# Attention inside a fused macaron block: transposed scores of both pairs of heads together, value products in four runs, turns and the inversion of sums moved within a group

**Profile.** How to read it: one execution, slowest core, us unless ns; L and a number is a source line. 1 busy time by engine, 2 the same in 40 slices (tenths; PEclk the granted TensorE clock), 3 DMA queues, 4 the chain that set the end, 5 groups by cost and what they waited for, 6 DMA issues and landing times.

```text
span 636.1 us, 8534 instructions; the slowest of 8 cores (634.4 to 636.1 us)
## 1 busy us (share of the span) xinstructions
PE 581.1 (91%) x3251; PEld 454.3 (71%) x3251; DVE 497.0 (78%) x845; ACT 421.3 (66%) x437; POOL 107.1 (17%) x105
## 2 busy tenths in 40 slices
PE   0497999999999999997997959999999899999998
PEld 0375777877778888876785725454467899997886
DVE  5999999999995999989755799889557655555543
ACT  6679999999976999953266846666741444443340
POOL 0000000000000000005158545566740000000000
PEclk9998999999999999998897977999999999999999
DMA  8963445455477665437325031112161655555641
GB/s 250 319 227 103 161 177 203 172 179 196 166 226 228 233 198 213 184 147 209 100 63 135 18 132 35 34 36 67 35 179 48 190 167 166 165 166 166 193 137 67
DMA packets 30841, 96.85 MB, mean 152 GB/s; under 512 B 4160, under 2 KB 5312, under 8 KB 30448
## 3 DMA queue, kind: packets, MB, share of 16 engines
q1 hardware_dynamic: 30384, 95.74, 45.8%
q0 software_dynamic: 416, 0.56, 0.4%
HBM read 70.07 MB, written 26.21 MB: 151 GB/s over the span
## 4 chain that ended last, share of the span: by engine, by line
PE 64%; ACT 20%; DVE 12%; issue 2%; DMA 1%; POOL 0%; SPq 0%; DVEq 0%; ACTq 0%
ACT f_wf L716 17%; PE f_ps L994 15%; PE f_ps L1348 10%; PE f_ps L1375 10%; PE f_ps L471 5%; PE at_po L1760 4%; PE f_ps L1018 3%; PE at_pst L1740 3%; PE at_psc L1774 3%; PE at_psc L1717 2%; DVE at_cm L1629 2%; ACT qkv_qa L330 1%; DMA f_wf<-codes 1%; PE f_ps L982 1%; PE f_ps L984 1%
## 5 line engine op out<-in xcount | busy, mean ns | idle before, releaser
L716 ACT ACTIVATE f_wf<-f_wf 128x2048 f32<-128x2048 f32 (+1 forms) x144 | 244.3, 1763 | 10.2 <-DVE f_wf L839 9.2
L994 PE MATMUL f_ps<-f_xt,f_hilo 128*128 128x512 f32 x528 | 125.6, 394 | 4.2 <-DVE f_hilo L871 4.2
L1018 PE MATMUL f_ps<-f_hilo,f_ht 128*128 128x512 f32 x528 | 123.1, 394 | 0.4 <-DVE f_hilo L871 0.4
L994 PEld LDWEIGHTS f_ps<-f_xt,f_hilo 128*128 128x128 f32 x528 | 100.2, 190 | 28.3 <-DVE f_hilo L871 4.6
L1018 PEld LDWEIGHTS f_ps<-f_hilo,f_ht 128*128 128x128 f32 x528 | 100.3, 191 | 22.3 <-DVE f_hilo L871 0.8
L1200 DVE TENSOR_TENSOR f_hilo<-f_wf,f_hilo 128x1024 fp32r<-128x1024 f32 x44 | 53.9, 1226 | 41.2 <-ACT f_hilo L1297 41.1
L1297 ACT ACTIVATE f_hilo<-f_wf 128x1024 fp32r<-128x1024 f32 x44 | 46.4, 1056 | 34.0 <-PE f_ps L1375 31.5
L1348 PE MATMUL f_ps<-f_xt,f_hilo 128*128 128x256 f32 x528 | 66.6, 282 | 0.0
L1348 PEld LDWEIGHTS f_ps<-f_xt,f_hilo 128*128 128x128 f32 x528 | 64.7, 188 | 0.2
L1375 PE MATMUL f_ps<-f_hilo,f_ht 128*128 128x512 f32 x264 | 62.2, 395 | 0.0
L374 POOL TENSOR_TENSOR qkv_wt<-qkv_wnat,qkv_wt 128x1024 fp32r<-128x1024 f32 x4 | 9.8, 2474 | 290.8 <-ACT qkv_wt L308 290.8
(11 more groups left out here) (171 smaller groups left out, 784.9 us busy)
## 6 DMA issues: line engine op xcount, KB each, us to landing
f_wf<-codes SPq DMA_DIRECT2D x44, 512.0 KB, 4.6
weights<-f_wf SPq DMA_DIRECT2D x44, 512.0 KB, 2.6
f_wf<-weights SPq DMA_DIRECT2D x44, 512.0 KB, 3.5
qkv_wnat<-w_qkv SPq DMA_DIRECT2D x12, 512.0 KB, 4.5
at_wnat<-w_o SPq DMA_DIRECT2D x8, 512.0 KB, 3.5
f_under_h<-x SPq DMA_DIRECT2D x4, 512.0 KB, 9.0
f_under_x<-x SPq DMA_DIRECT2D x1, 2048.0 KB, 11.5
x<-f_under_x SPq DMA_DIRECT2D x8, 256.0 KB, 3.4
```

The costliest lines, as they stand in the source:

```text
L716: act.activation(chunk(i), chunk(i), ACT.Prelu, scale=scale, bias=bias, alpha=alpha).then_inc(s_chain, 1)
L994: pe.matmul(out, w[wi][:, k, :], xt[:, xi, k, :], start=(k == 0 and wi == 0 and xi == 0), stop=False)
L1018: ins = pe.matmul(ps[:, OUT_BANKS[h][t], :], ht[:, hi, j, t * P:(t + 1) * P], w[wi][:, jj, :], start=(j == 0 and hi == 0 and wi == 0), sto ...
```

**Old kernel.**

| what | value |
|---|---|
| times of three runs | 637.72, 653.9 and 656.32 us |
| the profiled execution's own time | 637.84 us |
| its span, slowest core | 636.1 us |
| TensorE matmul busy | 581.1 us, 91% |
| VectorE busy | 497.0 us, 78% |
| ScalarE busy | 421.3 us, 66% |
| GpSimd busy | 107.1 us, 17% |
| granted TensorE clock, mean over the eight cores | 0.967 to 0.978 |
| share of the chain that ended last | PE 64%, ACT 20%, DVE 12% |
| value products (line 1760) | x448, 31.3 us busy |
| transposed scores (line 1740) | x64, 29.2 us busy in attention |
| exponentials (line 1579) | x64, 33.9 us busy, mean 543 ns |

**Reference program.**

```python
# x is 4 x 512 x 1024, fp32
x = x + 0.5 * ffn(layernorm(x), ...)
x = x + attn(layernorm(x), wq, wk, wv, wo)
x = x + 0.5 * ffn(layernorm(x), ...)

# attn: 32 query heads of 32 channels, 8 key/value heads, each shared by 4 query heads
q, k = rope(hidden @ wq.T), rope(hidden @ wk.T)
v = hidden @ wv.T
scores = q @ k.T / sqrt(32)
masked = where(causal, scores, NEG)
chunk_max = masked.reshape(..., n_chunks, 16).max(-1)
topk_idx = top_k(chunk_max, 8)                 # the 8 best chunks of 16 keys, per query and head
allowed = causal & (in_topk_chunk | k_pos < 128 | k_pos > q_pos - 128)
attn = softmax(where(allowed, scores, NEG))
out = (attn @ v) @ wo.T
```

**Change tried.** The order of a group is rewritten: both pairs of a key block are scored back to back, value products come in four runs of two blocks each instead of six single ones and one double one, and each turn stands after a run of value products. On VectorE the inversion of the sums moves to between the two row tiles and one group later; on GpSimd the division and two other operations change places.

```diff
--- before.py
+++ after.py
@@ -1455,9 +1455,8 @@
 
 
 
-    ORDER = [(SCORE, 0), (EXP, 3, 0), (EXP, 3, 1), (TURN, 1), (VALUE, 0, 0), (EXP, 2, 0), (VALUE, 1, 0), (EXP, 2, 1),
-             (VALUE, 2, 0), (EXP, 1, 0), (VALUE, 3, 0), (SCORE, 1), (EXP, 1, 1), (VALUE, 0, 1), (EXP, 0, 0), (VALUE, 1, 1),
-             (TURN, 0), (EXP, 0, 1), (VALUE, 2, 1), (VALUE, 3, 1)]
+    ORDER = [(SCORE, 0), (EXP, 3), (VALUE, 0, 0), (VALUE, 1, 0), (EXP, 2), (VALUE, 2, 0), (VALUE, 3, 0), (TURN, 1),
+             (SCORE, 1), (EXP, 1), (VALUE, 0, 1), (VALUE, 1, 1), (EXP, 0), (VALUE, 2, 1), (VALUE, 3, 1), (TURN, 0)]
     AHEAD = {0: 1, 1: 2}
     WB = 2
     HALVES = D // 512
@@ -1540,8 +1539,6 @@
         for t in reversed(range(OT)):
             edge_penalty(0, t)
         for G in range(N):
-            if G >= 2:
-                divide(G - 2)
             if G < N - 1:
                 edge_penalty(G + 1, 1)
             for j in reversed(range(FIRST, QT)):
@@ -1550,11 +1547,13 @@
                 square = prob[:, G % 2, :, AT[j]:AT[j] + P]
                 pool.affine_select(out=square, in_=square, pattern=[[0, GROUP], [1, P]], compare_op=ALU.is_ge,
                                    fill=0.0, base=0, channel_multiplier=-1).then_inc(s_dg, 1)
+            if G >= 2:
+                divide(G - 2)
             if G < N - 1:
                 edge_penalty(G + 1, 0)
+            w_lo(G)
             if G >= 2:
                 o_lo(G - 2)
-            w_lo(G)
         for G in range(N - 2, N):
             divide(G)
             o_lo(G)
@@ -1598,10 +1597,11 @@
         for G in range(N):
             for kind, *at in ORDER:
                 if kind == EXP:
-                    exp(G, *at)
+                    exp(G, *at, 0)
+                    exp(G, *at, 1)
                 if kind == TURN and G < N - 1:
                     place(G + 1, *at)
-                if kind == EXP and at == [2, 1]:
+                if kind == EXP and at == [2]:
                     w_hi(G)
                 if kind == TURN and at == [0] and G >= 2:
                     o_hi(G - 2)
@@ -1659,11 +1659,13 @@
         rows(0, 0)
         rows(1, 1)
         for G in range(N):
-            for t in range(OT):
-                if G + AHEAD[t] < N:
-                    rows(G + AHEAD[t], t)
-            if G >= 1:
-                invert(G - 1)
+            if G + AHEAD[0] < N:
+                rows(G + AHEAD[0], 0)
+            if G >= 2:
+                invert(G - 2)
+            if G + AHEAD[1] < N:
+                rows(G + AHEAD[1], 1)
+        invert(N - 2)
         invert(N - 1)
 
         def add_x(t, half):
@@ -1728,23 +1730,26 @@
                 ins = pe.transpose(pa[:, h, :], added[:, t, h, :], identf)
             ins.then_inc(s_pa, 1)
 
-        def score_t(G, j, pair):
-            n = EXPS * G + GROUP // 2 * (QT - 1 - j) + pair
-            if pair == 0:
-
-                pe.wait_ge(s_qa, OT * G + WIDE[j] // P)
-            after(pe, s_p, n - 1)
+        def score_t(G, j):
+            first = EXPS * G + GROUP // 2 * (QT - 1 - j)
+
+            pe.wait_ge(s_qa, OT * G + WIDE[j] // P)
             edged = 1 <= j <= 2
-            if edged and pair == 0:
+            if edged:
                 pe.wait_ge(s_edge, nth(G, j - 1) + 1)
-            ins = pe.matmul(pst[:, pair, :].rearrange("p (h n) -> p h n", h=2)[:, :, 0:WIDE[j]], ka[:, G, j * P:(j + 1) * P],
-                            qa[:, G, 2 * pair:2 * pair + 2, FROM[j]:OWN], start=True, stop=not edged)
+            for pair in range(2):
+                after(pe, s_p, first + pair - 1)
+                ins = pe.matmul(pst[:, pair, :].rearrange("p (h n) -> p h n", h=2)[:, :, 0:WIDE[j]], ka[:, G, j * P:(j + 1) * P],
+                                qa[:, G, 2 * pair:2 * pair + 2, FROM[j]:OWN], start=True, stop=not edged)
+                if not edged:
+                    ins.then_inc(s_st, 1)
             if edged:
-                for h in (2 * pair, 2 * pair + 1):
+                for h in range(GROUP):
                     at = h % 2 * OWN
-                    ins = pe.matmul(pst[:, pair, at + (j - 1) * P:at + j * P], edgepen[:, G % 2, j - 1, h, :], identb[:],
+                    ins = pe.matmul(pst[:, h // 2, at + (j - 1) * P:at + j * P], edgepen[:, G % 2, j - 1, h, :], identb[:],
                                     start=False, stop=h % 2 == 1)
-            ins.then_inc(s_st, 1)
+                    if h % 2 == 1:
+                        ins.then_inc(s_st, 1)
 
         def value(G, j, sums):
             if j == 0 and not sums:
```

**Estimate beforehand.** TensorE was taken to bound steady attention groups, until VectorE binds at about 9.7 us. Five groups saving about 1.0 us each, and the last two about as much each, make 7 us off 637.8 us: 631 us, range 627 to 649 us.

**Outcome.** The kernel needs nearly the same time, 0.45% less.

The changed kernel takes 635.3 us where the kernel before takes 638.2 us, a ratio of 0.9955 with a 95% interval of 0.9937 to 0.9973. That is 2.9 us where 7 us were forecast. (Every kernel of this study also has executions in which one die is granted a lower clock and which take 8 us or more longer; the times given are of the others, if nothing else is said.) The profiled execution took 634.81 us with a span of 633.0 us.

The account below looks back on a forecast made before the run.

Parts of the forecast that it names:

- The price of switching on TensorE: Steady attention groups: leaving value runs costs 0.15 us, entering about 0.11 us; fewer switches cut TensorE's group from 10.70 to about 9.6 us.
- VectorE's work does not change, and with its small gaps it needs about 9.7 us: Attention groups: VectorE's work stays the same, about 9.7 us a group, so VectorE becomes the bound in five groups.
- five groups, which were to save 5 us: Attention's five groups in which VectorE becomes the bound: each was to save about 1.0 us.
- held back a little: Last two attention groups: TensorE delayed a little by exponentials coming in twos and the copy of finished values; no separate size.
- The last two groups: End of attention: with little or no VectorE work, each saves about as much as the other groups, about 1.0 us.
- The way to a slower kernel: Attention: TensorE stalls on paired exponentials or the copy, four times 0.4 us a group, giving about 642 us; slower by over 2%: 0.04.

**Why the forecast of 7 us became 2.9 us.**

**The main cause.** In attention the new order lets TensorE do a group in 9.6 us, but in the changed kernel two things hold it above that, and each hides the other. First, ScalarE's copy of the finished values now stands behind the placing of the turned penalties and the rounding of divided values, so that TensorE waits 0.54 us in a group and a group takes 10.22 us. Second, VectorE's group became 11.0 us long, because a 0.17 us negation now falls into GpSimd's 2.37 us subtraction of weights and lasts 1.36 us. Groups 1 to 5 together took 51.28 us. With GpSimd's subtraction moved out of the way alone they took 50.72 us, with the copy moved forward alone 51.21 us, with both 48.20 us. The third part is group 6, the last but one, since the groups are counted from 0: TensorE stood for 1.97 us before the last group's values, since the inversion, now behind other work of VectorE, brings the division and so the copy late. With both edits, and the division kept ahead of GpSimd's subtraction in the last two groups, group 6 fell from 9.79 to 8.00 us, and attention up to the output products took 77.36 us, against 82.09 us in the changed kernel and 85.11 us before.

**The price of switching on TensorE was right.** Leaving value products was put at 0.15 us, entering them at 0.11 us, one changeover less for pairs scored together at 0.11 us, 1.1 us for a group in all, from 10.70 to about 9.6 us. With both holds removed the group took 9.62 us, and all of it was TensorE's work. The page "TensorEngine Tiling (Array Packing)" of the Trainium skill, section "Key Properties", states that changing the tiling mode drains TensorE. The trace agrees as far as it goes: runs of half a block, one, one and a half and two blocks of value products, whose stationary tiles are 32 columns wide, took 0.36, 0.57, 0.78 and 1.00 us, about 0.15 us above 0.42 us a block however long the run.

**The step that failed: "VectorE's work does not change, and with its small gaps it needs about 9.7 us".** Its instructions did not change; their neighbours did. In the changed kernel one negation in each group lasts 1.36 instead of 0.17 us, and VectorE needs 11.0 us. With both edits it came to 9.81 us where nothing collided (423.83 to 433.64 us, from one negation to the next), close to the forecast. The forecast read VectorE's busy time of a group as a constant, while the change moved GpSimd's operations against VectorE's. So five groups, which were to save 5 us, saved 2.2 us: in the changed kernel the copy set the pace of groups 2 to 4, and VectorE that of group 5 (10.84 us).

**The term that was mis-sized: TensorE "held back a little" by the copy.** It was 0.54 us in a group, half of what the order saves, and in the forecast it was given to the last two groups only. The chain is short: TensorE ends its values, makes the turn (0.41 us), and comes back for the next values after 1.07 us of scores and 0.41 us of transposed scores. ScalarE meanwhile waits for the turn, places it (0.59 us), rounds (0.42 us) and only then copies (0.60 us). Before, the turn stood ahead of the last values, and only an exponential stood between them and the copy.

**The last two groups.** They were to save about 1 us each. Group 6 lost 0.97 us (8.82 to 9.79 us) and group 7 saved 0.67 us. What the forecast left out on the other side is the start. Up to the first value run 1.11 us was saved; a wait of the kernel before, for a turn whose input VectorE had not finished, is gone:

```profile
394.92 0.65 PE L1728 MATMUL at_pa<-qkv_ident,at_added 128*128 128x128 f32 x4 [0.96 <-DVE at_added L1647]
```

Part of this saving is luck: on two other cores of the changed kernel, where TensorE's clock rose later, the same stretch took 12.05 instead of 11.48 us. The sum of the parts is 1.11 + 2.21 - 0.97 + 0.67 = 3.02 us, which is the difference of the spans (3.1 us) but for 0.1 us.

**The way to a slower kernel** that was named, stalls of four times 0.4 us in a group for pairs of exponentials, did not come about in the changed kernel: from group 1 on the longest such wait was 0.26 us, in group 6, where TensorE has no score tiles to make ahead, and the copy stalled it once in a group, by 0.54 us. The danger lay elsewhere: with TensorE's and ScalarE's new order alone, and VectorE and GpSimd as before, the kernel took 640.2 us against 638.3 us before. GpSimd's subtraction then met a VectorE operation with two inputs, which lasted 2.41 instead of 0.22 us, and one group took 14.03 us, 3.8 us over the others; part of that was spent at the lower clock behind the wait. So the moves on VectorE and GpSimd were worth about 5 us to the new order, and still left another collision behind. Which of these moves is needed for it was not tried one by one.

With both holds removed 3.0 us were won up to the output products, but only 1.5 us at the end of the kernel. For the two profiled executions, whose spans differ by only 0.5 us (633.0 and 632.5 us), the traces show where the rest is. The output products took 28.33 us in place of 27.70 us, of which 0.33 us is a new wait for divided values. And the slowest core came to the measured stretch of attention at 384.66 us in place of 382.85 us, ahead of anything that the edits touch; over the eight cores this point lay between 379.59 and 382.85 us in the changed kernel and between 380.48 and 384.66 us in this one. So a gain in attention is read from the stretches of the timeline, and one execution's total can hide 1.8 us of it. What stays open is why cores arrive so far apart. With the division kept early in the last two groups as well, 4.7 us were won up to the output products, and its one execution was also 4.7 us below the changed kernel; with a single execution that agreement may be chance.

**What to carry to other kernels.**

Before a queue is reordered, lay the timelines of VectorE and GpSimd side by side: busy time of VectorE is no constant when GpSimd's long operations move against its short ones, and here operations of 0.17 and 0.22 us came to last 1.36 and 2.41 us. When the bound engine is made faster, list for each of its waits how much slack the wait's whole chain has, with the queue order of the engines in it; here the saving was 1.1 us a group, and a copy two places too far back took 0.54 us of it. When two edits each give nothing, try them together before both are dropped: here they gave 0.6 and 0.1 us alone, and 3.1 us together over the same five groups.

**What the runs showed of the hardware.**

- Short VectorE operations were held by a GpSimd operation that had begun, to its end: a scalar product on four elements in each row lasted 1.36 us in place of 0.17 us beside a 2.37 us subtraction, and an operation with two inputs on 64 elements 2.41 us in place of 0.22 us, having begun 0.05 us behind one. Held were the scalar product and the operations with two inputs. The reduction over one element (0.16 us), the match and replace operations (0.17 us), the long reductions out of PSUM (1.75 us for two of them) and the inversion (1.75 us) kept their times where they began beside such a subtraction.
- GpSimd's masking of the diagonal holds VectorE too: with the subtraction moved, the negation of the narrow row tile lasted 0.46 us, from 426.07 to 426.53 us, and GpSimd's masking beside it ended at 426.50 us.
- In the kernel with the new order of TensorE and ScalarE alone, a stop of 1.88 us was followed by a lower clock of TensorE: in the next 4 us the mean granted clock was 0.61 after 1.00, with 0.50, the lower level of 1.2 GHz, from 431 to 434 us, and a pair of scores took 1.22 us in place of 0.71 us. The stop of 1.97 us in the changed kernel was not followed by one: the clock stayed at 1.00 from 455.40 to 462 us.
